# Half-chunk sums over the keys, an earlier routing step and 32 row buffers in a fused attention and mixture-of-experts layer

## The chip, the core and the metric

The kernel runs on one core of a Trainium2 chip. The metric is the device time of one execution, in microseconds (us). TensorE does matrix products, VectorE and ScalarE the elementwise work and reductions, GpSimd a few vector operations and all indirect (scattered) DMAs, and SP starts the plain DMAs. Each engine runs its own instructions in order and waits on semaphores.

## The reference, cut to what matters

```python
def ref(x, ...):                                  # x: 8 batches x 1024 tokens x 128
    q, k, v = x @ w_q.T + b_q, x @ w_k.T + b_k, x @ w_v.T + b_v
    attn = softmax(q @ k^T / sqrt(128)) @ v       # per batch
    x = layernorm(x + attn @ w_out.T + b_out)
    logits = x @ Wr + br                          # 16 experts
    topk_w, topk_idx = top_k(softmax(logits), 2)
    topk_w = topk_w / sum(topk_w)
    h = gelu(layernorm(x @ W1[e] + b1[e]) * g1[e] + be1[e])     # for every chosen expert e
    y = sum over the 2 chosen: topk_w * (h @ W2[e] + b2[e])
    return layernorm(x + y)
```

## The kernel before, in words

The order of the work is written out by hand, engine by engine, with semaphores between them.

**Attention.** There are 64 tiles of 128 query tokens, eight to a batch; four tiles make a chunk, so there are 16 chunks, C = 0 to 15. The last two are named B = 14 and A = 15. The step of tile s, with r = s % 4 its place in the chunk, is on TensorE: the scores of tile s+1 (`score`, six passes of 512 columns: each operand is split into a high and a low part, three passes a product, L499 to L501), a part of the next batch's projections (`project`), the transposes of tile s's probabilities (`turn`, L579), then a quarter of the sum over keys of the chunk before (`weigh(C - 1, r)`), then a routing step. The sum of a chunk needs the transposed probabilities of all its four tiles. It has eight key tiles: for the first four it is one fp32 product (L599, which the trace shows as two records), for the last four a product of three passes. All are 512 columns wide, the four query tiles side by side, in the bank `value_sum`. ScalarE copies the sum (`copy_values`), TensorE multiplies it by the merged value and output weights (`attend`, two halves of a chunk), and VectorE adds the residual (`attention_rows`, tile `summed`) and takes the statistics of the row norm.

**Routing.** From there to the expert buffers: GpSimd raises the variance to the power -1/2 (`scale`, tile `rstd`) and makes the logits; VectorE picks the two best experts (`pick_experts`, tile `picked_h`); TensorE counts, by products with 0/1 marks, how many rows each expert already has (`rank_picks`); VectorE turns this into row addresses and gates (`place_rows`); GpSimd writes the addresses (`addresses`) and scatters the rows with indirect DMAs, one for each tile and choice (`scatter(C, s)`, s = 0 for the first choice and 1 for the second), into `routed[s]` in DRAM, where every expert has a region. During chunk C the kernel attends C - 2 and places C - 3.

**Experts.** VectorE makes a table of 128-row tiles (`tile_table`), 80 for each choice. They are worked through in groups of four: 20 groups for the first choice (phase one, PHASE = 20), 20 for the second. SP writes padding behind the end of each region (`pads`) and loads the groups' rows into `row_in` (`rows`, L346). TensorE transposes them (`turn_rows`), multiplies by W1 (`first_product`), transposes the normed hidden rows (`turn_hidden`, L755) and multiplies by W2 (`second_product`). In TensorE's program `turn_rows(m + 4)` and `first_product(m + 3)` stand ahead of `second_product(m)`. VectorE adds the gated result to the input rows (phase one) or to the partial rows of phase one (phase two, `partial_in`), and GpSimd delivers each tile with an indirect DMA (`deliver`, L486), in phase one to `partial_rows`, in phase two, after the last row norm, to the output. Phase two can load no partial rows before phase one's last deliveries have landed. `take_result(g)` may not overwrite one of the three `row_out` buffers before the delivery of group g - 3 has landed.

**SP's queue** in the two phases, in order: rows of groups 0 to 11 (12 buffers), all 32 writes of `pads(1, ...)`, rows 12 to 19, rows 20 to 26, then, in turn, the partial rows of a group of phase two and the rows of the group seven further on. `rows(g)` waits for the delivery of group g - 12.

## Time and profile before

| | us |
|---|---|
| median of 3 runs | 589.81 (589.0 to 590.73) |
| the profiled execution | 588.84 |
| its span in the profile | 587.0 |
| granted TensorE clock over the span | 0.932 of full |

A profile is of one execution. Its busy times are the union of an engine's instructions; a matmul's end is modelled, so the distance from one start to the next is the better measure of what a pass costs. Times in a timeline are from the span's start.

### The profile page before, as it was taken

How to read it: one execution, taken by the hardware profiler on the slowest of the kernel's cores; microseconds unless marked ns; L12 is line 12 of the kernel's file. 1: busy time of each engine (PE TensorE's matmuls, PEld its weight loads, DVE VectorE, ACT ScalarE, POOL GpSimd, SP SyncE). 2: the span in 40 equal slices, each digit the busy share in tenths (PEclk: the TensorE clock that was granted, in tenths of full speed). 3: DMA queues.
4: the chain of work that ended last, by engine and by line, in shares of the span. 5: the costliest groups of instructions: out<-in, count | busy, mean ns of one | idle time of the engine just before them, and what ended most of it. 6: DMA issues, size and time to landing. Idle time of an engine off the chain costs nothing.

```text
span 587.0 us, 12439 instructions
## 1 busy us (share of the span) xinstructions
PE 499.6 (85%) x3019; PEld 388.7 (66%) x3019; DVE 432.7 (74%) x2069; ACT 357.8 (61%) x868; POOL 354.9 (60%) x450
## 2 busy tenths in 40 slices
PE   8999999999999999999984579959998368888740
PEld 5877777777777778777763257747876256666530
DVE  5879788778887788888876357747877188888970
ACT  3757987567665766657652046646776257877740
POOL 1011157576566665766777776775777347767775
PEclk9999999999999999999997699989999769898855
DMA  5900000011001100010000565555431145555310
GB/s 171 276 12 1 1 18 30 29 37 33 20 24 39 38 25 23 29 39 32 29 29 29 138 150 141 152 149 139 110 95 52 41 127 148 139 147 144 107 45 0
DMA packets 54677, 43.85 MB, mean 75 GB/s; under 512 B 10825, under 2 KB 48409, under 8 KB 54608
## 3 DMA queue, kind: packets, MB, share of 16 engines
q1 hardware_dynamic: 44240, 25.44, 16.8%
q0 software_dynamic: 9216, 17.07, 8.9%
q10 hardware_dynamic: 1152, 0.54, 0.4%
q8 instruction: 28, 0.46, 0.3%
q14 instruction: 41, 0.34, 0.2%
HBM read 22.73 MB, written 22.35 MB: 77 GB/s over the span
## 4 chain that ended last, share of the span: by engine, by line
PE 52%; DVE 12%; SPq 11%; issue 10%; POOL 8%; DMA 3%; ACT 3%; POOLq 0%; ACTq 0%; DVEq 0%
PE value_sum L599 9%; PE turned L579 9%; POOL partial_rows L486 5%; SPq L346 5%; PE scores L499 5%; PE scores L501 4%; PE scores L500 4%; SPq L353 4%; PE work L608 2%; PE value_sum L501 2%; PE value_sum L499 2%; PE value_sum L500 2%; SPq L338 2%; DVE raw_max L1053 2%; DVE row_out L1339 2%
## 5 line engine op out<-in xcount | busy, mean ns | idle before, releaser
L446 POOL DMA_INDIRECT routed_rows<-x,place x128 | 125.7, 982 | 46.8 <-issue 33.7
L486 POOL DMA_INDIRECT out_dram<-row_out,row_in x80 | 78.7, 984 | 42.2 <-issue 25.1
L486 POOL DMA_INDIRECT partial_rows<-row_out,row_in x80 | 78.8, 984 | 31.0 <-issue 22.5
L1053 DVE TENSOR_REDUCE raw_max<-scores 128x1 f32<-128x1024 f32 x64 | 78.2, 1221 | 15.5 <-PE scores L501 14.9
L943 ACT ACTIVATE actT<-turned,g_cols 128x128 f32<-128x128 f32 x160 | 60.4, 457 | 41.6 <-PE turned L755 41.6
L825 ACT ACTIVATE probs<-scores,minus_max 128x1024 f32<-128x1024 f32 x64 | 72.1, 1127 | 9.6 <-DVE minus_max L1055 9.6
L579 PE MATMUL turned<-ident,probs 128*128 128x128 f32 x512 | 67.1, 274 | 2.7 <-ACT probs L825 2.5
L836 ACT COPY pT<-turned 128x512 f32<-128x512 f32 x64 | 37.4, 585 | 45.0 <-PE turned L579 45.0
L579 PEld LDWEIGHTS turned<-ident,probs 128*128 128x128 f32 x512 | 58.2, 141 | 10.0 <-ACT probs L825 5.1
L599 PE MATMUL value_sum<-pT,x_tok 128*128 128x512 f32 x128 | 60.2, 594 | 0.0
L499 PE MATMUL scores<-xT_hi,qT_hi 128*128 128x512 f32 x128 | 55.3, 432 | 0.2 <-DVE xT_lo L1005 0.2
L1043 DVE TENSOR_TENSOR pT_lo<-turned,pT 128x512 fp32r<-128x512 f32 x64 | 44.1, 690 | 14.3 <-ACT pT L836 13.8
L1331 DVE BATCH_NORM_STATS2 row_stats<-scores 128x6 f32<-128x128 f32 x160 | 43.8, 289 | 14.5 <-PE scores L740 13.5
L933 ACT ACTIVATE normed<-scores,row_rstd 128x128 f32<-128x128 f32 x160 | 45.5, 370 | 10.1 <-DVE row_rstd L1320 8.3
L501 PE MATMUL scores<-xT_hi,qT_lo 128*128 128x512 f32 x128 | 50.5, 395 | 0.0
L500 PE MATMUL scores<-xT_lo,qT_hi 128*128 128x512 f32 x128 | 50.2, 392 | 0.0
L740 PE MATMUL scores<-weights,inT 128*128 x320 | 49.3, 300 | 0.0
L755 PE MATMUL turned<-ident,normed 128*128 128x128 f32 x160 | 27.0, 294 | 20.5 <-ACT normed L933 20.5
L740 PEld LDWEIGHTS scores<-weights,inT 128*128 128x128 f32 x320 | 41.4, 202 | 3.4 <-issue 0.8
L953 ACT ACTIVATE row_out<-total_row,row_rstd 128x128 f32<-128x128 f32 x80 | 25.6, 398 | 23.7 <-DVE row_rstd L1320 23.5
L394 POOL TENSOR_TENSOR rstd<-var,minus_half 128x4 f32<-128x4 f32 x16 | 16.7, 1042 | 38.2 <-DVE minus_mean L1087 38.0
L836 ACT CAST pT<-turned 128x512 fp32r<-128x512 f32 x64 | 38.2, 597 | 0.0
(225 smaller groups left out, 1145.1 us busy)
## 6 DMA issues: line engine op xcount, KB each, us to landing
row_in<-routed_rows SPq DMA_DIRECT2D x160, 66.0 KB
partial_in<-partial_rows SPq DMA_DIRECT2D x80, 64.0 KB
x_tok<-in_L_attn_x_dram SPq DMA_DIRECT2D x8, 512.0 KB, 4.6
routed_rows<-x,place POOLq DMA_INDIRECT x128, 2.4
routed_rows<-pad_row SPq DMA_DIRECT2D x24, 66.0 KB
partial_rows<-row_out,row_in POOLq DMA_INDIRECT x80
out_dram<-row_out,row_in POOLq DMA_INDIRECT x80
partial_rows<-pad_row SPq DMA_DIRECT2D x16, 64.0 KB
```

The source lines that it names most:

```text
L446: pool.indirect_dma_start(routed[s], bass.IndirectOffsetOnAxis(ap=place[rows_buffer(C)][:, t, s:s + 1], axis=0), x1[rows_buffer(C)][:, t, ...
L486: pool.indirect_dma_start(target, bass.IndirectOffsetOnAxis(ap=index, axis=0), row_out[g % OUT_BUFFERS][:, t, :], None, bounds_check=size ...
L499: pe.matmul(dst, a_hi, b_hi, start=start, stop=False)
L500: pe.matmul(dst, a_hi, b_lo, start=False, stop=False)
L501: return pe.matmul(dst, a_lo, b_hi, start=False, stop=stop)
L579: mm = pe.transpose(turned[:, h, t * P:(t + 1) * P], probs[s % 2][:, k * P:(k + 1) * P], ident[:])
L599: mm = pe.matmul(value_sum[:], x_tok[n][:, k, :], pT[c][h][:, i, :], **ends)
L740: mm = pe.matmul(dst[:, t * H:(t + 1) * H], operand[:, t * P:(t + 1) * P], weights[:, i, bass.ds(experts[t], 1), :], start=False, stop=(t ...
L825: act.activation(probs[s % 2][:], scores[s % 2][:].rearrange("p a b -> p (a b)"), ACT.Exp, bias=minus_max[:, s % 2:s % 2 + 1], accum_out=t ...
L836: act.copy(pT[c][h][:, :, r * P:(r + 1) * P], turned[:, h, :].rearrange("p (k q) -> p k q", k=KH))\
L943: a = act.activation(actT[g % 2][:, cols], turned[:, g % 2, cols], ACT.Gelu, bias=g_cols[:, 1, bass.ds(experts[t], 1)], scale=g_cols[:, 0, ...
L1053: then(dve.tensor_reduce(raw_max[:, b:b + 1], scores[b][:], AX.XY, ALU.max, negate=True))
```

## The change

- The sum over keys is made in halves of a chunk, two query tiles and 256 columns at a time (`weigh(C, a, h)`, h for the fp32 or the split keys). Half a = 0 of chunk C is summed within chunk C itself (at r = 2 and 3), half 1 in the next (r = 0 and 1). `copy_values` copies halves.
- Routing comes one chunk earlier: during chunk C the kernel attends C - 1 and places C - 2. The statistics are a step of their own (`statistics`), there are two `summed` tiles, and `place_rows` stands ahead of the scores' maximum at r = 2. In `place_rows` the ranks come ahead of the gates' sum. For B and A the logits are made on VectorE (`weigh_logits`).
- GpSimd's order follows: first-choice scatter of C - 2, `scale(C - 1)`, second-choice scatter.
- The four set-up steps of the value weights sit in the first two tiles.
- 32 row buffers instead of 12: SP issues all rows of both phases, with the padding writes in four pieces of eight after groups 8 to 11, and then the partial rows alone.
- The last tile of each phase is not delivered: 79 instead of 80.

```diff
-    ROW_BUFFERS, OUT_BUFFERS, PARTIAL_BUFFERS = 12, 3, 4
+    ROW_BUFFERS, OUT_BUFFERS, PARTIAL_BUFFERS = 32, 3, 4
...
+        def sum_bank(C, a):
+
+            return turned[:, 0, 0:HW] if C == A and a == 1 else value_sum[:, a * HW:(a + 1) * HW]
+
         def out_bank(C, a):
-            if C == B and a == 1:
-                return scores[0][:, 0, :]
-            if C == A:
-                return scores[1][:, a, :]
-            return work[:]
+            return scores[a][:, 0, :] if C == A else work[:]
...
+        def delivered_tiles(g):
+
+            return CHUNK - 1 if g % PHASE == PHASE - 1 else CHUNK
...
-            LEAD = 7
+
+            FIRST = 8
             await_scattered(0)
-            for g in range(ROW_BUFFERS):
+            for g in range(FIRST):
                 rows(g)
-            pads(1, range(0, E, 4))
-            for g in range(ROW_BUFFERS, PHASE):
+            for g in range(FIRST, PHASE):
                 rows(g)
+                if 4 * (g - FIRST) < E:
+                    pads(1, [4 * (g - FIRST)])
             await_scattered(1)
-            for g in range(PHASE, PHASE + LEAD):
+            for g in range(PHASE, GROUPS):
                 rows(g)
             sp.wait_ge(part_pad_in, 16 * E)
             for g in range(PHASE - OUT_BUFFERS, PHASE):
                 await_delivery(sp, g)
             for g in range(PHASE, GROUPS):
                 partial_rows(g)
-                if within(g + LEAD):
-                    rows(g + LEAD)
...
-            for C in range(B):
-                if C % 2 == 0:
-                    low_inputs(C // 2 + 1)
-                scale(C)
+            for C in range(CHUNKS):
+                if C >= 2:
+                    addresses(C - 2)
+                    scatter(C - 2, 0)
                 if C:
-                    addresses(C - 1)
-                    scatter(C - 1, 0)
-                if 1 <= C < B - 1:
-                    scatter(C - 1, 1)
-                residual(C + 2)
...
+                    scale(C - 1)
+                if 2 <= C < A:
+                    scatter(C - 2, 1)
+                if C < A:
+                    if C % 2:
+                        low_inputs((C + 1) // 2)
+                    residual(C + 1)
+            scatter(B - 1, 1, range(0, 3))
             scale(A)
-            addresses(B)
-            scatter(B, 0)
-            addresses(A)
-            scatter(A, 0)
-            scatter(B - 2, 1, range(1, CHUNK))
-            for C in (B - 1, B, A):
+            for C in (B, A):
+                addresses(C)
+                scatter(C, 0)
+            scatter(B - 1, 1, range(3, CHUNK))
+            for C in (B, A):
                 scatter(C, 1)
...
-            def weigh(C, r):
+            def weigh(C, a, h):
+
                 n, c = C // 2, C % 2
...
+                dst, cols = sum_bank(C, a), slice(a * HW, (a + 1) * HW)
+                pe.wait_ge(pT_ready[h], CHUNK * C + HALF * (a + 1))
...
+            def sum_step(C, r):
+
+                if r >= 2:
+                    weigh(C, 0, r - 2)
+                elif C:
+                    weigh(C - 1, 1, r)
...
+            def weigh_logits(C):
+                c = C % 2
+                dve.wait_ge(rstd_ready, 2 * C + 1)
+                dve.wait_ge(mask_ready, C)
+                dve.tensor_tensor(logits[:, :, 0:E], summed[c][:, :, D:DE],
+                                  rstd[:, c, :].rearrange("p (t a) -> p t a", a=1).to_broadcast([P, CHUNK, E]),
+                                  ALU.mult).then_inc(logits_ready, 1)
```

Two places show the new order. The first is the end of attention on TensorE, from the transposes of the last tile on; here it is before. `value_sum` is the sum over keys, `scores<-wvo,attnT` the output product of A and `picked_h` the marks that are counted.

```order
L579 MATMUL turned<-ident,probs 128x128 x8
L499 MATMUL value_sum<-pT_1,x_hi 128x512
...
L608 MATMUL work<-wvo,attnT 128x144 x2
L608 MATMUL scores<-wvo,attnT 128x144 x2
L599 MATMUL value_sum<-pT_0,x_tok 128x512 x4
L617 MATMUL scores<-picked_h,before 128x160
...
L499 MATMUL value_sum<-pT_1,x_hi 128x512
...
L608 MATMUL scores<-wvo,attnT 128x144 x4
```

After, in the same place, the sum's first half is made ahead of the last transposes, its second half goes to the free bank `turned`:

```order
L607 MATMUL value_sum<-pT_0,x_tok 128x256 x4
L585 MATMUL turned<-ident,probs 128x128 x8
L505 MATMUL value_sum<-pT_1,x_hi 128x256
...
L616 MATMUL scores<-wvo,attnT 128x144 x2
L607 MATMUL turned<-pT_0,x_tok 128x256 x4
L505 MATMUL turned<-pT_1,x_hi 128x256
...
L625 MATMUL scores<-picked_h,before 128x160
...
L616 MATMUL scores<-wvo,attnT 128x144 x2
```

Behind the last transposes stand three quarters of A's sum, where there were a quarter of B's and all of A's, and one chunk's output product instead of two. B's count now stands ahead of A's second output product.

The second place is the end of GpSimd's routing work, from the first-choice scatter of chunk B - 1 to the deliveries. `x_1` to `x_3` are the row buffers of chunks B - 1, B and A (before, B - 1 had `x_1` too and B - 2 `x_0`). Before:

```order
L446 DMA routed_rows<-x_1,place 133120x132 x4
L394 TENSOR_TENSOR rstd<-var,minus_half 128x4
...
L446 DMA routed_rows<-x_2,place 133120x132 x4
...
L446 DMA routed_rows<-x_3,place 133120x132 x4
L446 DMA routed_rows<-x_0,place 133120x132 x3
L446 DMA routed_rows<-x_1,place 133120x132 x4
L446 DMA routed_rows<-x_2,place 133120x132 x4
L446 DMA routed_rows<-x_3,place 133120x132 x4
L486 DMA partial_rows<-row_out,row_in 133120x128 x80
```

After:

```order
L455 DMA routed_rows<-x_1,place 133120x132 x4
L401 TENSOR_TENSOR rstd<-var,minus_half 128x4
L404 TENSOR_TENSOR shift<-minus_mean,rstd 128x4
L455 DMA routed_rows<-x_1,place 133120x132 x3
L401 TENSOR_TENSOR rstd<-var,minus_half 128x4
...
L455 DMA routed_rows<-x_2,place 133120x132 x4
...
L455 DMA routed_rows<-x_3,place 133120x132 x4
L455 DMA routed_rows<-x_1,place 133120x132
L455 DMA routed_rows<-x_2,place 133120x132 x4
L455 DMA routed_rows<-x_3,place 133120x132 x4
L492 DMA partial_rows<-row_out,row_in 133120x128 x79
```

Both last powers (B's and A's) now stand behind the scatter of B - 1, three second-choice scatters stand between them, and nine instead of fifteen follow the last first-choice scatter.

## Rows read from the trace of the kernel before

**Rows 1.** Which share of the span each engine is busy, from the page

```profile
PE 499.6 (85%) x3019; PEld 388.7 (66%) x3019; DVE 432.7 (74%) x2069; ACT 357.8 (61%) x868; POOL 354.9 (60%) x450
```

**Rows 2.** Busy us of each engine by stretch (stretch, its length, engines)

```profile
200.00:237.50 37.50, 37.26 (x211) 29.19 (x209) 30.75 (x106) 24.71 (x49) 24.46 (x36) 1.00 0.09 30
...
475.40:582.50 107.10, 74.30 (x492) 59.52 (x492) 83.13 (x560) 71.86 (x222) 78.69 (x80) 0.82 0.40 112
```

**Rows 3.** Timeline of TensorE, chunk in attention (start, us, line, operation)

```profile
225.18 0.26 PE L557 MATMUL work<-wx_hl,xT_hi 128*128 128x36 f32 x1
...
226.63 0.26 PE L558 MATMUL work<-wx_hl,xT_lo 128*128 128x18 f32 x1
...
233.05 0.40 PE L499 MATMUL scores<-xT_hi,qT_hi 128*128 128x512 f32 x1
...
234.44 1.04 PE L579 MATMUL turned<-ident,probs 128*128 128x128 f32 x8
235.32 1.88 PE L599 MATMUL value_sum<-pT,x_tok 128*128 128x512 f32 x4
237.04 0.65 PE L608 MATMUL work<-wvo,attnT 128*128 128x144 f32 x4
```

**Rows 4.** Who waited for whom, one batch of attention (total, times, longest)

```profile
PE work L617 <- DVE xT_lo L1005: 0.2, 1, 0.2
```

**Rows 5.** Timeline of TensorE, end of attention

```profile
301.28 1.09 PE L579 MATMUL turned<-ident,probs 128*128 128x128 f32 x8 [1.06 <-ACT probs L825]
...
304.53 0.73 PE L608 MATMUL work<-wvo,attnT 128*128 128x144 f32 x4 [0.77 <-ACT attnT L842]
```

**Rows 6.** Timeline of VectorE, statistics of the last chunk

```profile
315.83 0.87 DVE L1080 BATCH_NORM_STATS2 stats<-summed 128x6 f32<-128x128 f32 x4
...
317.22 0.16 DVE L1087 TENSOR_SCALAR minus_mean<-mean_var 128x4 f32<-128x4 f32 x1
```

**Rows 7.** Timelines of GpSimd, from the last chunks' scatters to the end

```profile
313.78 1.08 POOL L446 DMA_INDIRECT routed_rows<-x,place  x1 [0.79 <-POOL x L439]
...
318.68 1.04 POOL L394 TENSOR_TENSOR rstd<-var,minus_half 128x4 f32<-128x4 f32 x1
...
331.76 0.97 POOL L446 DMA_INDIRECT routed_rows<-x,place  x1 [0.30 <-issue]
...
354.30 1.00 POOL L486 DMA_INDIRECT partial_rows<-row_out,row_in  x1 [2.46 <-DVE row_out L1339]
...
400.03 0.98 POOL L486 DMA_INDIRECT partial_rows<-row_out,row_in  x1 [4.55 <-DVE row_out L1339]
...
460.62 0.98 POOL L486 DMA_INDIRECT partial_rows<-row_out,row_in  x1 [0.30 <-issue]
475.40 0.98 POOL L486 DMA_INDIRECT out_dram<-row_out,row_in  x1 [13.80 <-ACT row_out L953]
...
523.50 0.98 POOL L486 DMA_INDIRECT out_dram<-row_out,row_in  x1 [0.30 <-ACT row_out L953]
...
581.50 0.98 POOL L486 DMA_INDIRECT out_dram<-row_out,row_in  x1 [0.30 <-issue]
```

**Rows 8.** Timelines of SP's DMA issues in the expert phases

```profile
334.72 32.74 SPq L346 DMA_DIRECT2D row_in<-routed_rows  x48
367.98 0.35 SPq L328 DMA_DIRECT2D routed_rows<-pad_row  x1
...
388.24 52.18 SPq L346 DMA_DIRECT2D row_in<-routed_rows  x60
463.38 1.88 SPq L353 DMA_DIRECT2D partial_in<-partial_rows  x4
...
468.40 1.88 SPq L353 DMA_DIRECT2D partial_in<-partial_rows  x4
```

**Rows 9.** Who waited for whom, first expert phase

```profile
PE scores L731 <- DMA row_in<-routed_rows: 5.8, 1, 5.8
```

**Rows 10.** Who waited for whom, boundary and second expert phase

```profile
DVE total_row L1339 <- DMA partial_in<-partial_rows: 22.8, 13, 13.5
```

More of the change, by code:

```diff
@@ L163, in post_ln_moe_layer @@
             x_res = [sb1(f"x_res{i}", [P, CHUNK, DE]) for i in range(2)]
-            summed = sb1("summed", [P, CHUNK, DE])
+            summed = [sb1(f"summed{i}", [P, CHUNK, DE]) for i in range(2)]
             logits = sb1("logits", [P, CHUNK, E + 8])
@@ L274, in await_delivery @@
         def await_delivery(engine, g):
-            engine.wait_ge(delivered[g % OUT_BUFFERS], 16 * CHUNK * (g // OUT_BUFFERS + 1))
+            engine.wait_ge(delivered[g % OUT_BUFFERS],
+                           16 * sum(delivered_tiles(i) for i in range(g % OUT_BUFFERS, g + 1, OUT_BUFFERS)))
         def expert_registers(engine, name):
@@ L483, in deliver @@
                 target, size = (out_rows_v, N) if second(g) else (partial, E * REGION)
-                for t in range(CHUNK):
+                for t in range(delivered_tiles(g)):
                     index = rows[:, t, column:column + 1].bitcast(U32)
@@ L665, in batch @@
                         score(s + 1)
+                    if n == 0 and j < 2:
+                        values_setup(2 * j)
                     if projecting:
@@ L870, in batch @@
                     s = TILES * n + j
+                    C, r = s // CHUNK, s % CHUNK
+                    last = s + 1 == NB * TILES
                     if projecting and j in PROJECTION_AT:
@@ L873, in batch @@
                     take_turned(s)
-                    if s + 1 < NB * TILES:
+                    if not last:
                         exponent(s + 1)
@@ L877, in batch @@
                         high_inputs(n + 1)
-                    route_step(s // CHUNK, j % CHUNK)
+                    if r == 0 and C >= 2:
+                        normalise(C - 2)
+                    if r == 1 and C >= 2:
+                        exponent_of_logits(C - 2)
+                    if r == 1 and C:
+                        copy_values(C - 1, 1)
+                    if r == 3:
+                        copy_values(C, 0)
                     if n == 1:
@@ L1119, in place_rows @@
                                   places[:, c:c + 1, :].to_broadcast([P, CHUNK, 2 * E]), ALU.add).then_inc(rank_taken, 1)
-                sync(behind=1)
-                then(dve.scalar_tensor_tensor(out=share[:, 2, :], in0=share[:, 0, :], scalar=1e-9, in1=share[:, 1, :],
-                                              op0=ALU.mult, op1=ALU.max))
+                dve.wait_ge(exp_ready, C + 1)
+                then(dve.tensor_reduce(share[:, 0, :], expd[:, :, 0:E], AX.X, ALU.add))
                 dve.wait_ge(rank_taken, C + 1)
@@ L1126, in place_rows @@
                                        rank[:].rearrange("p t s e -> p (t s e)"), ALU.mult))
-                sync(behind=1)
-                then(dve.reciprocal(share[:, 3, :], share[:, 2, :]))
+                then(dve.tensor_tensor(share[:, 1, :], expd[:, :, E], expd[:, :, E + 1], ALU.add))
                 sync(behind=1)
@@ L1131, in place_rows @@
                 dve.tensor_reduce(place_f[:], rank_k[:], AX.X, ALU.add).then_inc(place_ready, 1)
+                sync()
+                then(dve.scalar_tensor_tensor(out=share[:, 2, :], in0=share[:, 0, :], scalar=1e-9, in1=share[:, 1, :],
+                                              op0=ALU.mult, op1=ALU.max))
+                sync()
+                then(dve.reciprocal(share[:, 3, :], share[:, 2, :]))
                 dve.wait_ge(x1_ready, C + 1)
@@ L1162, in route_step @@
             def route_step(C, r):
-                if r < 2 and C >= 2:
-                    attention_rows(C - 2, r)
-                if r == 2 and C >= 3:
-                    place_rows(C - 3)
-                if r == 3 and C >= 2:
+                if r % 2 == 0 and C:
+                    attention_rows(C - 1, r // 2)
+                if r == 0 and C >= 2:
                     pick_experts(C - 2)
+                if r == (2 if C == A else 3) and C:
+                    statistics(C - 1)
             def batch(n):
```

155 lines of the change are left out of this document (76 added, 79 removed).

## The prediction, made before the changed kernel had run

> **What bounds the kernel now.** I read the busy shares first, then a table of busy time by stage, then each stage's timeline and waits. The program is three stages in a row, and each has its own limit.
>
> *Attention, up to 302.* The whole-span share of TensorE is 85% [rows 1], but the stage table shows it at 37.26 of 37.50 us in one batch, with VectorE at 30.75 and ScalarE at 24.71 [rows 2]. TensorE is the bound here and has no room: whatever is added to it is paid. Its only wait in a batch is 0.2 us, for a VectorE split [rows 4].
>
> *The tail, 302 to 332.7.* GpSimd sends the first-choice rows of the last chunks: the last of these scatters starts at 331.76 and ends at 332.7 [rows 7]. Only then may SP load rows (334.72 [rows 8]), and the first delivery starts at 354.30, 21.6 us after that scatter. In between GpSimd sends 15 second-choice scatters and still idles 2.46 us ahead of the delivery [rows 7], so those 15 cost nothing.
>
> *The two expert phases.* Here GpSimd is the bound. Deliveries follow each other at (581.50 - 523.50)/45 = 1.289 us when nothing is late. The first phase runs from 354.30 to 461.6 (460.62 + 0.98), 107.3 us, where 79 gaps and a last one of 0.98 make 102.8; 4.25 of the rest is the one stall ahead of 400.03 (4.55 less the usual 0.30). Then come 13.8 us without a delivery, and the second phase takes 107.1 us for the same 80, so 4.3 us are lost in it [rows 7].
>
> **The change, part by part.**
>
> *Half sums on TensorE: +1.8 us.* Per chunk the fp32 half of the sum goes from 8 records of 512 columns (two for each of four tiles of keys) to 16 of 256, and the split half from 12 passes of 512 to 24 of 256. The fp32 record takes (237.04 - 235.32)/4 = 0.430 us, of which 0.427 is 2 x 512 columns at 2.4 GHz; so halving costs at most 16 x 0.003 less what is there already, 0.02 us a chunk. The split pass takes (234.44 - 233.05)/6 = 0.232 us, where 512 columns are 0.213: 0.019 over. If that is a fixed cost, 256 columns take 0.107 + 0.019 = 0.126; if it goes with the columns, 0.116; the floor is the 36- and 18-column passes, (226.63 - 225.18)/13 = 0.111, each with its own weight load [rows 3]. I take 0.121, between fixed and proportional: 24 x 0.121 - 12 x 0.232 = +0.12 a chunk, 1.8 us over 15.5 chunks. Bounds: -2.0 (0.111) and +4.0 (0.126 and the 0.02).
>
> The floor row shows that a load and a pass fit into 0.111 us. The Trainium skill (TensorE: Matmul & The Clock Gate, Back-to-back issue gap) puts the isolated gap at N/2.4 + 2.5 ns, 109 ns for 256 columns, which would make the change free; but its sustained figures in the same section, 81 ns at 128 columns and 131 at 512, make a half product about three quarters of a whole one, which speaks against the change. The trace agrees with neither at 512 columns (0.232). By the isolated figure the sum would be 2.7 us under one at half of 0.232, by the sustained ratio some 20 us over it.
>
> *Start of the program: +0.7.* The four set-up steps of the value weights now sit two to a tile, and each goes TensorE, VectorE, TensorE. I count a wait of 0.5 us for the first and 0.25 for the last; the price is bounded by nothing below and by about 1.5 above. Nothing hides it, as TensorE is full.
>
> *Routing one chunk earlier, and the tail: -1.9.* In the steady state every step moves from one place of full TensorE to another, so it gains nothing. VectorE's statistics leave the attention step, and the ranks go ahead of the maximum, where VectorE waited for scores; VectorE has 18% idle [rows 2], and I price the stalls at nothing, 1 us at most over the stage. In the tail it matters. Ahead of the last transposes TensorE now has one half sum more (1.72 + 1.48), two output products and a rank, together 4.6 us, and loses the wait of 1.06 for the last exponent, whose cover (score, products, sum) is now longer. So they start at 301.28 + 4.6 - 1.06 = 304.8 instead of 301.28 [rows 5]. After them remain one half-sum part (1.48), the copy wait (0.77 before [rows 5]), a product, and the last half sum (3.2). TensorE could reach the last product at about 312. But ahead of it now stands the rank product of chunk B, which waits for VectorE's picks, these for GpSimd's rstd of B, and that for the four scatters of B-1 queued ahead of it. By my count the place of B-1 is known at 304.2, four scatters of 1.27 and 1.2 ahead of them (0.4 of address work and the 0.79 of idle [rows 7]) bring 310.5, rstd 311.5, logits and picks 313.6, rank 314.0, product and row sums 315.3. There the statistics of A begin, against 315.83 [rows 6].
>
> From there: 1.55 to the variance and mean [rows 6], 1.1 for rstd and 0.2 for the shift, B's addresses and start 1.2, eight scatters with one more start, 11.3. The last ends at 330.8, before 332.7: -1.9. Before, twelve scatters were queued from 313.78 on with one rstd among them [rows 7]; now eight remain, but they wait for the statistics. The expert table, ready about 3 us sooner, stays hidden behind the scatters. With the two items above, the end of the scatters moves by 1.8 + 0.7 - 1.9 = **+0.6**. The six second-choice scatters less behind it are worth nothing: GpSimd will idle longer ahead of its first delivery, which still waits for rows, products and roots.
>
> *Padding in four pieces: 0.* Of twelve groups loaded, then 32 padding writes (20.3 us of SP's time, 367.98 to 388.24), then group 12 [rows 8], only the order changes. The stall is TensorE's 5.8 us wait for rows [rows 9], which stand in its program ahead of the product four groups back: group 12's load ahead of the product of group 8. In the new order exactly the same 48 loads and 32 writes precede group 12. Groups 9 to 11 come 5 to 15 us later and group 11 becomes a stall of its own of about 1.7 us, but group 12 is late by the same total. I keep 4.25. If the queue were to run without its hitches, up to 1.5 could come back.
>
> *79 deliveries a phase: -1.3 in each.* One gap of 1.289 each.
>
> *32 row buffers.* SP no longer waits for deliveries in the first phase and issues 28 groups of rows, from 388.24, ahead of the first partial rows, where there were 15. A pair of groups takes 468.40 - 463.38 = 5.02, so one 2.51: 28 take 70.3, up to 458.5; at the pace of the first twelve (32.74/12 = 2.73) it is 464.7. The last delivery lands in time for 463.38 [rows 8], 1.3 sooner now. So the boundary gets between nothing and 2.6 us later, and gains 0.6 because the second partial group comes 2.5 sooner. I take **-0.2**.
>
> In the second phase neither VectorE (83.13 of 107.1) nor ScalarE (71.86) is full [rows 2], and SP's queue is what held it up. It issued partial rows and row loads in turn, 5.02 us a group at best against GpSimd's 4 x 1.289 = 5.16, and often more; VectorE waited 22.8 us for partial rows in 13 waits, 13.5 of it at the boundary, 9.3 in the phase [rows 10]. From 523.50 on deliveries kept their pitch [rows 7]. Now partial rows stand alone in SP's queue at 2.51. Then 78 gaps + 0.98 = 101.5, and I leave 0.7 for a hitch: 102.2 against 107.1, **-4.9** (of which 1.3 is the delivery left out). Bounds: -1.3 (all stalls stay) and -5.6.
>
> **The sum.** +0.6 - 1.3 (first phase) - 0.2 - 4.9 = -5.8 us. The profiled execution took 588.84 at a span of 587.0, so 583.0; the median of the runs is 0.97 above it, so 584.0.
>
> **Rivals.**
> 1. *The half passes cost more* (the other side). One mechanism, at L499 to L501 in the sums: if a 256-column pass takes over 0.137 us, 24 x 0.016 x 15.5 more than taken eats the 5.8. That would be so if the load of the weights no longer hid behind a pass this short: the floor's 0.111 and the 0.107 of moving in series are 0.218, and halfway between hidden and not, at 0.165, it is 24 x 0.044 x 15.5 = +16, 600. The Trainium skill's sustained figures, above, point the same way. The floor of 0.111 [rows 3] speaks against it; the absence of any 256-column pass in the trace leaves it. Chance 0.05.
> 2. *The load queue pays at the boundary*: row loads at 2.73 a group plus landing beside them, partial rows 3 to 4 us late, and a little more stretch in attention: about -1.5, 588.3. For it: SP's first twelve groups; against it: groups 12 to 22 went at about 2.6. Chance 0.10.
> 3. *Attention gets shorter*: passes at the 0.111 floor, no start cost, the padding stall halved: -4.5 - 2 on top, 577.5. Chance 0.15.
> 4. *Second phase keeps its stalls*, since they come from row landings or the delivery queue: -2.2, 587.6. Chance 0.10.
> The forecast, 581 to 587: 0.60.
>
> **How the numbers follow.** No change means within 0.3%, 1.8 us. Rivals 1, and a third of 2, are the slower side: 0.08. Within 0.3% are the rest of 2 and part of 4: 0.10. The range 578.5 to 589 leaves out rival 1 and half of rival 3.
>
> **What would show it.** Right: the 256-column pass at 0.116 to 0.126; last transposes of attention near 307; last first-choice scatter ending near 333.3; a stall of about 4 us in the first phase's deliveries; no wait for partial rows after the boundary; 79 deliveries at 1.289. Wrong: TensorE waits inside a batch, partial rows issued well after the last delivery lands, or a padding stall that is gone.

## The result, and the profile after

The change made the kernel slower: 596.0 us, median of 4 runs (594.89 to 597.91), against 589.96 for the kernel before on the same chip, a ratio of 1.0107 with a 95% interval of 1.0074 to 1.014. Forecast were 584.0 us and a range of 578.5 to 589.0. The profiled run has a span of 593.4 us, 6.4 more than before.

The rival on the slower side rested on the price of the narrower passes. TensorE's timeline (start and duration in us) has them at (227.79 - 226.61)/10 = 0.118 us each, inside the forecast 0.116 to 0.126 [rows 3]:

```profile
226.61 0.28 PE L506 MATMUL value_sum<-pT_lo,x_hi 128*128 128x256 f32 x1
...
227.79 0.28 PE L507 MATMUL value_sum<-pT,x_lo 128*128 128x256 f32 x1
...
230.18 1.89 PE L607 MATMUL value_sum<-pT,x_tok 128*128 128x256 f32 x8
```

The busy time by stretch (stretch, length, then PE, PEld, DVE, ACT and POOL busy) shows TensorE with a hole that it did not have [rows 2]: 36.58 of 37.50 us where 37.26 stood. The waits from 90 to 300 us name it: a split of VectorE (`xT_lo`, the low part of the next batch's transposed x), up to 1.2 us late, once in a batch; before, the same wait came to 1.2 us in sum over these 210 us, here to 4.5 [rows 4]:

```profile
200.00:237.50 37.50, 36.58 (x244) 32.68 (x244) 31.42 (x103) 24.65 (x51) 23.50 (x33) 1.00 0.09 29
486.70:588.90 102.20, 70.36 (x492) 55.96 (x492) 84.06 (x560) 70.81 (x223) 77.58 (x79) 0.87 0.28 84
```

```profile
PE work L616 <- DVE xT_lo L1021: 4.5, 5, 1.2
```

VectorE's timeline ahead of such a wait, and GpSimd's beside it:

```profile
256.48 0.28 DVE L1145 TENSOR_TENSOR rank<-work,base 128x128 f32<-128x128 f32 x1
256.69 0.22 DVE L1149 TENSOR_REDUCE gate_sum<-expd 128x4 f32<-128x64 f32 x1
256.82 1.85 DVE L1151 TENSOR_TENSOR rank_k<-picked_h,rank 128x128 f32<-128x128 bf16 x1
...
259.53 1.22 DVE L1069 TENSOR_REDUCE raw_max<-scores 128x1 f32<-128x1024 f32 x1
...
260.92 0.68 DVE L1021 TENSOR_TENSOR xT_lo<-work,xT_hi 128x512 fp32r<-128x512 f32 x1
```

```profile
255.98 1.31 POOL L433 TENSOR_TENSOR x_lo<-x_tok,x_hi 128x512 fp32r<-128x512 f32 x1
257.24 1.28 POOL L423 TENSOR_TENSOR x_res<-x_tok,bvo_bc 128x512 f32<-128x512 f32 x1
```

A 128x128 multiplication that takes 0.28 us elsewhere takes 1.85 and ends when GpSimd's two passes end. It now stands ahead of the maximum, so maximum, split and TensorE are late.

GpSimd's timeline from the last first-choice scatter on (duration after the start; the wait before it in brackets), against [rows 7]:

```profile
341.52 0.96 POOL L455 DMA_INDIRECT routed_rows<-x,place  x1 [0.30 <-issue]
...
367.72 0.99 POOL L492 DMA_INDIRECT partial_rows<-row_out,row_in  x1 [13.80 <-DVE row_out L1375]
...
410.76 0.98 POOL L492 DMA_INDIRECT partial_rows<-row_out,row_in  x1 [1.94 <-DVE row_out L1375]
...
470.00 0.98 POOL L492 DMA_INDIRECT partial_rows<-row_out,row_in  x1 [0.30 <-issue]
486.74 0.98 POOL L492 DMA_INDIRECT out_dram<-row_out,row_in  x1 [15.75 <-ACT row_out L969]
...
587.94 0.98 POOL L492 DMA_INDIRECT out_dram<-row_out,row_in  x1 [0.30 <-issue]
```

and SyncE's issues (start, duration, count), against [rows 8]; the last group of rows keeps the first partial rows back until 475.45, 5.45 us behind the start of the last delivery, where 2.76 stood (463.38 - 460.62):

```profile
398.80 75.90 SPq L353 DMA_DIRECT2D row_in<-routed_rows  x112
475.45 82.09 SPq L360 DMA_DIRECT2D partial_in<-partial_rows  x80
```

Only one wait for partial rows is left, at the boundary [rows 10]:

```profile
DVE total_row L1375 <- DMA partial_in<-partial_rows: 14.6, 1, 14.6
```

Stage by stage, from starts in the two profiles (last column what was forecast):

| | before | after | change | forecast |
|---|---|---|---|---|
| start of the last transposes of attention | 301.28 | 317.58 | +16.3 | +6.0 |
| from there to the start of the last first-choice scatter | 30.5 | 23.9 | -6.5 | -5.4 |
| from there to the first delivery | 22.5 | 26.2 | +3.7 | 0 |
| first delivery to the last of phase one | 106.3 | 102.3 | -4.0 | -1.3 |
| from there to the first of phase two | 14.8 | 16.7 | +2.0 | -0.2 |
| phase two, start of first to start of last | 106.1 | 101.2 | -4.9 | -4.9 |

The loss is in the first row, ten microseconds over its forecast. The third and the fifth add 5.9 us that the sum had not counted (the fifth was the prediction's rival 2), the second and the fourth give back 3.8 more than forecast, and the last is as forecast.

### The profile page after: what moved, and what is told of

Same layout as the page of the kernel before. It is cut to its first block, busy times and chain, and to the rows that moved or that the text cites. A ratio compares the mean times of both kernels' runs of the same rounds, so it can differ in the third digit from the quotient of the medians.

```text
span 593.4 us, 13140 instructions
## 1 busy us (share of the span) xinstructions
PE 505.9 (85%) x3339; PEld 426.2 (72%) x3339; DVE 446.8 (75%) x2073; ACT 358.9 (60%) x884; POOL 352.1 (59%) x444
## 4 chain that ended last, share of the span: by engine, by line
PE 46%; DVE 16%; issue 10%; SPq 8%; ACT 8%; POOL 8%; DMA 2%; ACTq 1%; POOLq 0%; DVEq 0%
PE turned L585 7%; PE value_sum L607 7%; PE scores L505 4%; SPq L353 4%; PE scores L507 4%; PE scores L506 4%; DVE raw_max L1069 4%; POOL out_dram L492 3%; POOL partial_rows L492 3%; PE work L616 3%; ACT row_out L969 2%; ACT normed L949 2%; PE turned L771 2%; DVE rank_k L1151 2%; PE value_sum L505 2%
## 5 line engine op out<-in xcount | busy, mean ns | idle before, releaser
L492 POOL DMA_INDIRECT partial_rows<-row_out,row_in x79 | 77.6, 983 | 39.4 <-issue 22.5
L401 POOL TENSOR_TENSOR rstd<-var,minus_half 128x4 f32<-128x4 f32 x16 | 16.7, 1042 | 72.4 <-DVE minus_mean L1104 72.4
L607 PE MATMUL value_sum<-pT,x_tok 128*128 128x256 f32 x248 | 58.7, 379 | 0.0
L607 PEld LDWEIGHTS value_sum<-pT,x_tok 128*128 128x128 f32 x248 | 44.7, 190 | 4.8
```

What stands on the lines that cost most here:

```text
L492: pool.indirect_dma_start(target, bass.IndirectOffsetOnAxis(ap=index, axis=0), row_out[g % OUT_BUFFERS][:, t, :], None, bounds_check=size ...
L607: mm = pe.matmul(dst, x_tok[n][:, i, :], pT[c][h][:, i, cols], **ends)
```

## The experiments

In each, "tile 63" is the start of the last transposes of attention, "a batch" the distance of tiles 12 and 60 divided by 6 (37.28 us before, 38.44 after), and "held" the sum of what the operations of one line took above their own shortest time. The recorded expectations quote somewhat smaller sums, as they count a part of attention (rank_k 11.4, minus_max 4.4 and 9.1).

**GpSimd's passes moved, first place.**

```
-    scale(C - 1); scatter(C - 2, 1); low_inputs(...); residual(C + 1)
+    residual(C + 1); scale(C - 1); scatter(C - 2, 1, range(0, 2)); low_inputs(...)
+    scatter(C - 2, 1, range(2, CHUNK))
```

> The changed kernel with one edit on GpSimd: residual(C+1) runs ahead of scale(C-1) instead of behind scatter(C-2,1), and low_inputs runs between the second and third instruction of scatter(C-2,1). Nothing is left out. Theory P (GpSimd's elementwise passes x_lo and x_res slow VectorE's rank_k, which reads two operands from SBUF, from 0.28 us to 0.59 and 1.85 us, and rank_k now stands ahead of the maximum): rank_k falls to 0.28 to 0.30 us in every chunk, TensorE's wait for xT_lo (4.5 us in sum from 90 to 300 us) falls under 1 us, the last transposes of attention begin some 5 us earlier (317.6 to about 312.5), and the time is about 591 us. Rival Q (the steps of place_rows are simply too long ahead of the maximum, GpSimd has nothing to do with it): rank_k may get shorter, the waits stay, 595 us or more.

Measured: 595.77 us, ratio to before 1.0108 (1.0074 to 1.0143); tile 63 at 317.40, a batch 38.43. No gain, as the rival said, but the timeline shows why that proves nothing: rank_k is at 0.28, and another step with two operands in SBUF is held instead, also ahead of a maximum.

```profile
253.35 1.33 DVE L1131 TENSOR_TENSOR shifted<-logits 128x72 f32<-128x72 f32 x1
254.60 0.28 DVE L1135 TENSOR_TENSOR picked_h<-expert_ids,top_i 128x128 bf16<-128x128 f32 x1
254.81 1.21 DVE L1071 TENSOR_REDUCE raw_max<-scores 128x1 f32<-128x1024 f32 x1
```

Held: rank_k 11.6 us in the changed kernel; here shifted 6.7 and minus_max 5.2.

**weight_means in quarters.**

```
-    if n == 0 and j >= 6: weight_means(j - 6)
+    if n in (1, 2) and r in (1, 2): weight_means(n - 1, 2 * (j // CHUNK) + r - 1)
```

> The changed kernel with weight_means cut into quarters (four experts each), one behind route_step at r 1 and 2 of batches 1 and 2, and ScalarE's centre moved to batch 3. Nothing is left out. Theory S (the start-up loses 3 to 4 us because two VectorE reductions of 2.28 us now meet the first attention rows and statistics, which come a chunk earlier): TensorE's waits of 0.68 at 52.2, 2.20 at 59.1 and 0.83 at 62.9 us go, the transposes of tile 12 begin at about 71 us instead of 74.1, and the time is about 593 us. Rival (the start-up loss lies in values_setup, which is crowded into two tiles): tile 12 stays within 0.7 us of 74.1, and the time stays at 596.

Measured: 593.58 us, 1.0074 (1.0051 to 1.0098). Tile 12 begins at 69.51 instead of 74.08, tile 63 at 313.76: the crowding cost 3.8 us that reach the end of attention, more than expected. So the crowded set-up steps are not the cause of this part; their own price was not measured by itself.

**place_rows cut in two.**

```
+    place_rest(C - 2)      # gate sums, rank_k, place_f, gates: behind low_turned(s) at r == 2
```

> The changed kernel with place_rows cut in two: the two additions that free the bank stay ahead of the maximum, the rest (gate sums, rank_k, place_f, gates) runs behind low_turned. GpSimd's order is that of the changed kernel, nothing is left out. Theory P: rank_k still shows 0.59 and 1.85 us or nearly so (it meets GpSimd's passes at another time), but the maximum no longer waits for it; TensorE's wait for xT_lo falls under 1 us; about 591 us. Rival Q expects the same time. What tells them apart is the run with the passes of GpSimd moved: under Q that run gains nothing and this one gains it all. A third reading (the per-batch loss is the narrower passes themselves): both stay at 595 or more.

Measured: 589.58 us, 1.0014 (0.9997 to 1.0031); tile 63 at 311.34, a batch 37.36, and no wait of TensorE for xT_lo from 90 to 300 us. It gains 6.4 us, but does not separate the theories: rank_k comes later than GpSimd's passes and is not held either (the most of any step is minus_max, with 2.2 us).

**The phases alone**, on the attention of before.

> The kernel before with the phase part of the change alone: 32 groups of row buffers, SyncE's new order with the padding in four pieces, 79 deliveries a phase; attention and routing as before. Nothing is left out. By the sum of the prediction (phase one -1.3, boundary -0.2, phase two -4.9): 583.5 us. By the profile of the changed kernel (phase one -1.6 to -4, boundary +2, phase two -4.9): 583.5 to 585.5 us with the first partial rows asked for 5 us behind the start of the last delivery. If the phase-one saving seen was only the later start of its deliveries: phase one within 1.5 us of before less 1.3.

Measured: 585.41 us, 0.9938 (0.9919 to 0.9956). Phase two 106.1 to 102.9, phase one 106.3 to 102.05, the boundary +0.8, but the first delivery starts 3.1 us later (357.37) although the last first-choice scatter starts only 0.4 later (332.16). The granted clock, in 4 us stretches, is 1.00 from 334 to 362 before; here it is 0.81, 0.50, 0.50 and 0.91 from 338 to 354.

**GpSimd's passes moved, second place** (low_inputs behind the third instruction of scatter(C-2,1)).

> The changed kernel with residual(C+1) ahead of scale(C-1), and low_inputs between the third and fourth instruction of scatter(C-2,1), one place later than in the run before, where x_lo met VectorE's `shifted` (1.33 us instead of 0.21) once in each batch. Nothing is left out. Theory P (a pass of GpSimd over two operands in SBUF slows what VectorE reads from SBUF alone, and the place decides what it meets): rank_k and shifted are both at 0.21 to 0.29 us, since x_lo now meets the maximum, which reads PSUM; TensorE's waits for xT_lo (4.5 and 5.9 us in sum) go, a batch takes 37.7 us instead of 38.7, transposes of tile 63 begin at about 312 us instead of 317.6, time about 591 us. Rival Q (place_rows ahead of the maximum is too long by itself): a batch stays at 38.5 us or more, time 595.

Measured: 593.87 us, 1.0078 (1.0049 to 1.0107); tile 63 at 315.08, a batch 38.08. Missed: rank_k and shifted keep their own times, and now minus_max, a 128x1 step that reads SBUF alone, is held in 13 of its 64 places, 9.9 us in sum (line, count, then ns least, median, most):

```profile
L1073 DVE SCALAR_TENSOR_TENSOR minus_max<-raw_max,shift_q x64: 219/220/1253, 13.8 to 312.2; 128x1 f32<-128x1 f32 x64
```

**34 unread products** ahead of the first rows, with the quarters and the cut. (These are products whose result nobody reads; they keep TensorE busy while it waits. The kernel before and the changed kernel have 24.)

> The changed kernel with three edits together: place_rows cut in two, weight_means in quarters, and unread_products(34) instead of 24 ahead of the first rows. Nothing is left out. The first two by their own runs: 596.0 - 6.4 - 2.4 = 587.2 us. Theory C (TensorE stands idle for 2.1 to 2.5 us ahead of the first rows, against 1.8 in the kernel before, and is then granted 0.5 for 8 to 10 us, which puts the first delivery some 3 us later): with the idle time filled the granted clock stays at 1.0 up to the first delivery, the first delivery starts about 21.6 us behind the last first-choice scatter instead of 24.6 to 25.3, and up to 3 us more go, 584.2 to 585.5 us. Rival (the late first delivery is the padding's transfers on ScalarE's queue): the clock stays up, and the first delivery is still over 24 us behind.

Measured: 590.11 us, 1.001 (0.9991 to 1.0028); 3 us more than the first two edits should give, and the clock did what was expected. From the start of the last first-choice scatter to the first delivery it is 23.5 us (335.75 to 359.26), against 25.9 with the cut alone (335.88 to 361.74): -2.4. The kernel before has 22.5. By stretch, with the cut alone and then here (granted clock third from the end):

```profile
338.00:348.00 10.00, 7.14 (x32) 4.07 (x31) 0.00 (x0) 0.99 (x2) 7.56 (x9) 0.81 0.49 119
348.00:358.00 10.00, 9.85 (x51) 6.91 (x49) 6.76 (x42) 4.52 (x13) 0.28 (x1) 0.68 0.54 123
```

```profile
338.00:348.00 10.00, 8.46 (x47) 4.63 (x46) 0.51 (x3) 0.67 (x2) 7.57 (x8) 1.00 0.47 117
348.00:358.00 10.00, 8.50 (x64) 6.47 (x64) 8.39 (x53) 5.58 (x16) 0.17 (x1) 1.00 0.55 124
```

The rival (the padding writes on ScalarE's queue) is not out, though. With the clock up, the first delivery is still 1.0 us further behind than in the kernel before. The changed kernel asks for the first rows 4.4 us behind the start of the last first-choice scatter (345.90 - 341.52), where it was 3.0 (334.72 - 331.76), and ScalarE's eight padding writes, which must land first too, are issued until 0.7 us after that start (335.07 + 7.16), where they ended 2.2 us ahead of it (324.84 + 4.73). Before, then after:

```profile
324.84 4.73 ACTq L918 DMA_DIRECT2D routed_rows<-pad_row  x8
```

```profile
335.07 7.16 ACTq L934 DMA_DIRECT2D routed_rows<-pad_row  x8
345.90 4.11 SPq L353 DMA_DIRECT2D row_in<-routed_rows  x6
```

In the twelve profiles with the new attention these rows are asked for 3.9 to 4.6 us behind, in the four with the old one 3.0 to 3.4. No run moved the padding by itself, so that it is the cause is not shown.

What ate the gain is a loss of 4 us at tiles 17 and 18 (the expectations call the place tile 19): tiles 16 to 20 take 22.5 us, with the cut alone 18.6. A quarter of weight_means met x_lo and x_res, and its 128x4 scaling was held for both passes. TensorE then waited 2.2 us, and behind this wait it was granted half the clock for 3.4 us (101.3 to 104.8):

```profile
L1194 DVE TENSOR_SCALAR weight_mean<-tab x8: 169/338/2504, 59.8 to 127.8; 128x4 f32<-128x4 f32 x8
```

The same run has the padding stall back, 2.75 us ahead of 403.37.

**SyncE's order at the boundary.**

```
-    for g in range(PHASE, GROUPS): rows(g)                    # ahead of the partial rows
+    for g in range(PHASE, PHASE + LEAD + 2): rows(g)          # LEAD = 10
...
     for g in range(PHASE, GROUPS):
         partial_rows(g)
+        if g >= PHASE + 2 and within(g + LEAD): rows(g + LEAD)
```

> The run with the three edits, and SyncE's rows(32) to rows(39) taken from ahead of the first partial rows to behind them, one each behind partial_rows(22) to (29). Nothing is left out. Theory B (SyncE's queue is the bound at the boundary: the first partial rows go out 3.5 to 6.6 us behind the start of the last delivery, where 2.8 stood before, and the idle time of GpSimd follows one for one, 13.9 to 17.0): the first partial rows go out 2.8 us behind, the gap is 13.6 to 13.8 us, and 0 to 3 us are won against the run with the three edits. Rival (the gap follows the granted clock, which is 0.5 there): it stays above 14.5 us.

Measured: 585.01 us, 0.9924 (0.9896 to 0.9953). The first partial rows go out 2.75 us behind the last delivery (463.63 - 460.88) and GpSimd idles 13.57. In eight kernels both numbers go together (us behind the start of the last delivery, us idle): 2.76 and 13.80, 3.50 and 13.88, 4.12 and 14.58, 4.75 and 15.15, 5.45 and 15.75, 5.91 and 16.43, 6.56 and 17.01, here 2.75 and 13.57. The total fell by 5.1 us against the run with the three edits, more than the 0 to 3 expected, and the order explains only a part: the time between the phases fell by 1.6 (16.1 to 14.6), while 1.9 lie in attention (tile 63 at 309.26 instead of 311.20), where the program is the same; here the hold at tile 17 was as long (2.50 us), but the clock stayed up behind it.

**FIRST = 16**, the padding pieces later.

> The run before this one with FIRST = 16 instead of 8, so that the four pieces of padding go out behind rows(16) to rows(19). Nothing is left out. If the stalls inside phase one (2.0 us in sum over the pitch of 1.289) come from the padding pieces that stand in SyncE's queue ahead of the rows: phase one from first to last delivery start falls from 102 to 103 us to about 101, 1 to 2 us won. If they come from the start of the pipeline or the clock: no change (within 0.3%).

Measured: 584.61 us, 0.9925 (0.9898 to 0.9953). Phase one falls from 103.4 to 100.9 us and no stall over 0.7 us is left. Of these 2.5 us the padding's stall is 1.7 (2.0 of idle time ahead of 401.65 in the run before, less the usual 0.3). The rest, two short stalls 11 and 17 us into the phase, goes with the granted clock: it was 0.5 from 362.4 to 365.8 in the run before and stayed up here. The total moved by 0.4 only, since this run was granted 0.5 from 100.7 to 104.1, behind the hold (tile 20 at 111.52 against 109.83).

**All mended parts.**

> All mended parts together: place_rows cut in two, weight_means in quarters, residual ahead of scale and low_inputs behind the third instruction of scatter(C-2,1), 34 unread products, SyncE's rows(32) to (39) behind the first partial rows, FIRST = 16. Nothing is left out. Theory P: in the runs with weight_means in quarters a tensor_scalar of 128x4 took 2.50 us, because GpSimd's x_lo and x_res stood beside it, and TensorE waited 2.2 us at tile 19; with GpSimd's passes moved every such step takes under 0.3 us and that wait is gone: against the run with FIRST = 16 (584.6 us) some 2.2 us are won, about 582.4 us. If it isn't the passes: 584 us or more and the long tensor_scalar is still there.

Measured: 587.05 us, 0.996 (0.9945 to 0.9976). Missed: the hold at tile 19 is gone, but with the scatters later by the cut, x_res meets the statistics and holds a 128x4 step, about once in a batch (6 times, 8.4 us in sum), so a batch takes 38.40:

```profile
225.43 1.48 DVE L1107 TENSOR_SCALAR var<-mean_var 128x4 f32<-128x4 f32 x1
```

**The phases alone, mended** (34 products, order, FIRST = 16 on the kernel before).

> The kernel before with the phase part alone, mended: 32 groups of row buffers, 79 deliveries a phase, FIRST = 16, SyncE's rows(32) to (39) behind the first partial rows, 34 unread products. Attention and routing as before. Nothing is left out. Against the run of the phases alone (585.4 us): granted clock up to the first delivery -2.5, first partial rows 2.8 instead of 4.1 us behind the last delivery -1.0, padding out of the queue -0.5 to -1.5: about 581 us. If the narrower sums are worth what was forecast of them (their part of the sum was +0.6 us in attention and the tail against the kernel before), this kernel and the one with all mended parts are within 1 us; if they cost more even when mended, this one is the faster by 2 us or more.

Measured: 580.77 us, 0.9849 (0.9822 to 0.9876), as expected, and 6.3 us lower than the kernel with all parts in the run before. By the expectation's own rule that would speak against the narrower sums; the next runs show that it is the hold.

**Narrow passes.**

```
-    pool.tensor_tensor(x_res[c][:, :, 0:D], ...)       # x_lo the same
+    pool.tensor_tensor(x_res[c][:, :, 0:W], ...)       # W = D if C < 2 else 4
```

> The changed kernel, with GpSimd's two passes x_res (128x512) and x_lo (128x512) cut to 4 of each 128 columns from the second use of each buffer on, so they last about 0.1 us instead of 1.3; every wait and every other step stays, place_rows whole ahead of the maximum. What is left out: the residual and the low parts are those of an earlier batch in the other columns. It tells apart what the moved passes could not, since moving them only moved what they held up (rank_k 11.4 us in sum in the changed kernel; shifted 6.7 and minus_max 4.4 us when moved; minus_max 9.1 us at the second place). Theory P (these holds are the loss of a batch): rank_k, shifted, minus_max are all at their own 0.28, 0.21 and 0.22 us, a batch takes 37.7 us instead of 38.7, the transposes of tile 63 begin near 312.5 us, time 590 to 591 us. Rival Q (the 2.4 us of place_rows ahead of the maximum are too much even when nothing holds them up): a batch takes 38.3 us or more, 594 us.

Measured: 588.43 us, 1.001 (0.9991 to 1.0029), 7.6 less than the changed kernel, or 5.7 by the ratios to the kernel before (1.0107 and 1.001), which itself ran 1.6 us faster on this chip. This is more than forecast. Nothing on VectorE was moved, place_rows is whole and ahead of the maximum, and rank_k (here L1154) is free; in the changed kernel it was L1151:

```profile
L1151 DVE TENSOR_TENSOR rank_k<-picked_h,rank x16: 277/596/2165, 64.5 to 332.8; 128x128 f32<-128x128 bf16 x16
```

```profile
L1154 DVE TENSOR_TENSOR rank_k<-picked_h,rank x16: 281/282/302, 64.6 to 326.1; 128x128 f32<-128x128 bf16 x16
```

A batch takes 37.32 us and tile 63 begins at 310.88, 6.7 earlier. This is the run that decides: the length of place_rows costs nothing that can be told by itself (a batch took 37.28 us in the kernel before), the hold is the loss.

**Quarters where no pass stands** (r 2 of chunks 2 to 9), on the run with FIRST = 16.

> The run with FIRST = 16 (place_rows cut in two, quarters of weight_means, 34 unread products, SyncE's order mended), with the quarters of weight_means at r 2 of chunks 2 to 9, one each, where GpSimd issues scatter and no pass stands, and centre in batch 5. Nothing is left out. Theory P: no quarter is held up (one took 2.50 us where 0.17 is its own, and TensorE waited 2.2 us), tiles 16 to 20 take 18.8 us instead of 22.5, and 584.6 - 2.5 to 3.5 = 581 to 582 us. If the loss at tile 19 was a transfer of x and not the hold: it stays, 584.6 us.

Measured: 581.38 us, 0.988 (0.9855 to 0.9906). Tiles 16 to 20 take 18.65 us, tile 63 begins at 306.52, and the scaling of a quarter takes 0.43 us at most.

**The hold by itself.**

> A kernel of its own, nothing of the layer is computed, the output is zeros: VectorE runs twelve kinds of operation, four of each, first alone and then each beside one pass of GpSimd (tensor_tensor of 128x512, the size of x_lo and x_res), which starts about 0.2 us ahead of it. Theory P as far as the runs of the layer bear it out: a multiplication of two operands in SBUF, with one of them in bf16 as in rank_k too, a tensor_scalar from SBUF and the small scalar_tensor_tensor whose operands are all in SBUF wait for the end of the pass (0.8 to 1.3 us more), while what reads PSUM (maximum, product and scaling from PSUM) and the sum over one operand in SBUF keep their time. Rival: every operation of VectorE that touches SBUF is held, or slowed in proportion to its size; then the reduction and the reads of PSUM (which write SBUF) are longer too.

Measured, per line over four operations alone and four beside a pass of 1.26 us: least and most are the two cases.

```profile
L64 DVE TENSOR_TENSOR c<-h,b x8: 292/675/1060, 7.2 to 34.7; 128x128 f32<-128x128 bf16 x8
L65 DVE TENSOR_TENSOR c<-ps,b x8: 280/286/293, 8.5 to 40.4; 128x128 f32<-128x128 f32 x8
L66 DVE TENSOR_SCALAR c<-a x8: 170/552/937, 9.8 to 46.1; 128x4 f32<-128x4 f32 x8
L68 DVE TENSOR_SCALAR c<-ps x8: 280/286/291, 11.7 to 57.8; 128x128 f32<-128x128 f32 x8
L69 DVE SCALAR_TENSOR_TENSOR small<-a,b x8: 219/573/925, 13.0 to 63.5; 128x1 f32<-128x1 f32 x8
L71 DVE COPY c<-a x8: 226/610/993, 14.0 to 69.4; 128x128 f32<-128x128 f32 x8
L72 DVE TENSOR_REDUCE small<-a x8: 275/282/286, 15.1 to 75.1; 128x1 f32<-128x128 f32 x8
L73 DVE TENSOR_REDUCE small<-ps x8: 1214/1220/1225, 16.3 to 81.7; 128x1 f32<-128x1024 f32 x8
```

The tiles a, b and h lie in SBUF, ps in PSUM. An operation with two operands in SBUF (the second may be bf16), a scaling or a copy from SBUF to SBUF waits for the end of the pass, whatever its own size; the same scaling and product from PSUM, a sum over one SBUF operand, a reciprocal and a maximum of eight (0.17 to 0.18 us both ways) do not. The rival, a general slowing, is out. A product of 0.29 us that starts 0.35 us into the pass takes 1.06, so it ends 0.15 us behind it. The Trainium skill (SBUF — State Buffer, SBUF: two separate sides) says that GpSimd and an operation of VectorE that has two SBUF inputs, or that runs in a mode with two ports, share one pair of ports as an exclusive lock, which the first to start keeps for its whole instruction. For the products with two SBUF inputs the trace agrees, with these 1060 ns behind a pass that had started first; in which mode the scaling and the copy ran, no run here shows.

**The two best, side by side.**

> The kernel with all parts of the change, mended (the one with the quarters at r 2), beside the next one on one chip. Nothing is left out. The half sums and the earlier routing against the attention of before, both with the mended phase part: in the profiles tile 63's transposes begin 4.1 us later (306.5 against 302.4) and the tail to the last first-choice scatter is shorter (26.0 against 33.3 us), so that scatter starts 331.1 - 335.4 = some 4 us earlier. If that reaches the end, this kernel is the faster by 2 to 4 us: about 579 us against 581 to 582. Rival: they are level within 0.3%, as their medians so far are (581.4 and 580.8 us on different chips).

> The kernel before with the mended phase part alone, on the same chip as the kernel ahead. Nothing is left out. 581 to 582 us if the half sums, mended, are worth 2 to 4 us; level with it within 0.3% otherwise.

Measured on one chip: all parts 579.92 us, 0.9855 (0.9837 to 0.9874); phases alone 580.79 us, 0.9878 (0.9863 to 0.9894). Level within what can be told, as the rival said. The 4 us of the expectation were mistaken: the last first-choice scatter starts at 331.3 against 332.5, 1.1 earlier, and the first deliveries at 354.49 and 354.66. The earlier profiles had it at 331.06 and 332.88 too; the 335.4 that the expectation took for it is the second scatter behind it. So the half sums and the earlier routing, mended, bring nothing that can be told, and what the change is worth lies in its phases. Both kernels beat the kernel before and the change as made.

The kernel with all parts is the same as in the run with the quarters at r 2, and shows how much one profile can mislead. Its phase one took 100.8 us there and 103.2 here. The first 20 us of it, there and here (granted clock third from the end):

```profile
354.40:374.40 20.00, 18.29 (x142) 15.01 (x142) 15.05 (x104) 12.53 (x37) 15.10 (x16) 1.00 0.56 143
```

```profile
354.40:374.40 20.00, 18.71 (x126) 15.46 (x124) 12.52 (x88) 11.09 (x33) 13.19 (x14) 0.83 0.51 136
```

With the clock at 0.5 from 357.6 to 364.4, deliveries came 2.0 and 0.8 us late at 366.76 and 372.71; with the clock up none did.

## Why the prediction was wrong, by its steps

- **Half passes +1.8**: within its bounds, and a little high. A pass took 0.118 us where 0.121 was taken, which makes 24 x 0.118 - 12 x 0.232 = 0.05 a chunk, 0.7 us in all; the rival on their cost fell.
- **Work moved ahead of the last transposes (+3.5) and start +0.7**: right in sum once the rest is mended. Tile 63 begins at 306.52, 5.2 us later than before, forecast "near 307"; with 0.7 for the passes the three terms make 4.9. Neither of these two was measured by itself.
- **"I price the stalls at nothing, 1 us at most over the stage"**: the step that failed. Two causes, each shown by a run: the hold by GpSimd's passes, 6.7 us at tile 63 (narrow passes), and the two reductions of weight_means, which met attention rows and statistics, 3.8 us (quarters), 4.8 with the quarters clear of the passes. Together 10.5 us, where 16.3 - 6.0 = 10.3 were unforeseen. The price came from VectorE's idle share [rows 2], and it was right that the 2.4 us of place_rows find room there; what it left out is that a moved step meets other neighbours on another engine, and waits for them.
- **Tail**: right within 1.1 us (its working, 315.3 and the terms behind it, adds up to 330.65, not 330.8).
- **First delivery as far behind the scatters as before**: missed, +3.7. Some 2.4 is TensorE at 1.2 GHz from 350.9 to 361 after 2.5 us of idling ahead of the first rows; filling the gap gave back 2.4 in both pairs of kernels (25.9 to 23.5, and 25.2 to 22.8 on the attention of before). On the attention of before that is all of it: with the gap filled the first delivery is 22.8 and, in the pair, 22.2 us behind, as in the kernel before (22.5). With the new attention 0.6 to 1.4 us is left in the six profiles with 34 products, the size by which the first rows are asked for later (4.4 against 3.0 us in the changed kernel); the later padding writes of ScalarE's queue would explain it, but no run tested them.
- **Padding order 0 and a stall of 4**: missed on the good side, the stall is 1.9 where 4.55 stood. With the pieces behind groups 8 to 11 it differs from kernel to kernel: 2.75 and 2.0 us with the 34 products, 1.6 with the narrow passes, 0.8 us or less in five others, whose first delivery is 24.6 us or more behind the scatters. With FIRST = 16 it is gone in all six profiles. That a late first delivery hides it is likely, but the changed kernel has a late delivery (26.2) and the stall, so it is not shown.
- **Boundary -0.2**: missed, +2.0. The prediction's own rival 2 named the mechanism (28 groups at 2.71 us each, where its upper bound took 2.73) and gave it 1 in 10. The runs with eight groups behind the partial rows took it back (14.4 to 14.6 us, 14.8 before).
- **Phase two -4.9 and 79 deliveries**: right, 102.2 us forecast and measured; the other profiles with this part have 102.2 to 104.0. That it came out to the tenth is luck.

## What to carry to other kernels

Before moving a step of VectorE (or a pass of GpSimd), write down which of its operations read two operands from SBUF, or scale or copy from SBUF to SBUF, and what GpSimd streams at that moment: even a 128x1 step waits for the rest of the pass, and a held step waits for two if they follow each other without a gap. An idle share does not show that, and moving the pass only chooses another victim, so test with the pass made short. Price a new order of a DMA queue by its total up to the first transfer that is waited for, and look at what the granted clock does where TensorE idles a little longer than before.

## What the runs showed of the hardware that was not expected

- A 128x4 scaling on VectorE took 2.50 us instead of 0.17 beside two GpSimd passes in a row, a 128x1 step up to 1.25 instead of 0.22.
- The kernel before idled TensorE 1.76 us between its unread products and its first rows and kept the full clock. At 2.08 us (the phases alone) and 2.54 us (the changed kernel) it fell to 0.5 for 10 us. The length of the idle time alone does not decide it: 2.14 us with the narrow passes and 1.26 us with FIRST = 16 were each followed by 3.4 us at 0.5.
- GpSimd's idle time at the boundary rises by 3.4 us while the issue of the first partial rows moves back by 3.8 (2.75 to 6.56): a late entry in one queue is paid almost whole. The two kernels left out of the eight fit too (5.36 and 15.78, 7.54 and 17.86).
